# Layer one's expert outputs in the weights' staging area, with another order of the scatters and loads around them

## The edit

Layer one's first 64 of 78 outputs get a place each: the weights' staging area, which is moved to the end of the scratch space and is free once the weights are split. The other 14 have a ring of five. The row ids get a column per block. GpSimd scatters all inputs of the second group before any output. SyncE, and not GpSimd, loads the first group's outputs, from its step 18 of the second group on. The Toeplitz loads that fall on the second group's early outputs are made after those are scattered. VectorE combines the first group's tiles from step 16 (before: 8) and prepares the convolution's input in two batches of eight tiles (before: four of four).

```diff
-XS_RING, YS_RING, XN_RING, YG_RING, XNT_RING = 6, 6, 4, 8, 3
+XS_RING, YS_RING, XN_RING, YG_RING, XNT_RING = 6, 5, 4, 8, 3
+EARLY = 2 * E * HID // D - NB
...
-        rowid = sb("rowid", [P, YS_RING], I32)
+        rowid = sb("rowid", [P, G * NB], I32)
...
+        w1st = scratch(E * HID)
+        w2st = scratch(E * HID)
+
+        early0 = tview[:, used[0] - 2 * E * HID:used[0]].rearrange("p (n c) -> p n c", c=D)
...
+        late = lambda n: n - NB - EARLY
+
+        def wait_for_place(eng, n):
+
+            if NB + EARLY + YS_RING <= n < G * NB:
+                eng.wait_ge(s_yst[late(n) % YS_RING], 16 * (late(n) // YS_RING))
...
-            return ysb[:, n % YS_RING, :] if n < G * NB else ysb1[:, last(n), :]
+            if n >= G * NB:
+                return ysb1[:, last(n), :]
+            if n < NB:
+                return early0[:, EARLY + n, :]
+            return early0[:, n - NB, :] if n < NB + EARLY else ysb[:, late(n) % YS_RING, :]
...
-            if t == 0:
+            if t == 0 and g == 0:
+                eng.wait_ge(s_yfirst, 16 * NB)
+            if t == 0 and g:
+                eng.wait_ge(s_yearly, 16 * EARLY)
                 for r in range(YS_RING):
-                    eng.wait_ge(s_yst[r], 16 * len([n for n in range((q + 1) * NB) if n % YS_RING == r]))
+                    eng.wait_ge(s_yst[r], 16 * len([n for n in range(NB - EARLY) if n % YS_RING == r]))
...
+        TD = 2 * T_PLACES * TC // ((ROUNDS - 2) * ROUND)
+        late_toeplitz = lambda c: c < EARLY_TOEP.stop and c + TD > EARLY_TOEP.start
+        LATE = [c for c in range(0, T_PLACES * TC, TD) if late_toeplitz(c)]
...
+            FIRST_LOAD = 18
...
+                        if toeplitz and FIRST_LOAD <= r * ROUND + u < FIRST_LOAD + TG:
+                            outputs_of_tile(sp, 0, 0, r * ROUND + u - FIRST_LOAD)
                         if toeplitz and not start and not end and u % 2 == 0:
                             c = (r - 1) * (ROUND // 2 * TD) + u // 2 * TD
-                            load_toeplitz(c, TD, c, s_toep)
+                            if not late_toeplitz(c):
+                                load_toeplitz(c, TD, c, s_toep)
...
             expert_io(0, 1, toeplitz=True)
+            sp.wait_ge(s_yearly, 16 * EARLY)
+            load_toeplitz(LATE[0], TD * len(LATE), LATE[0], s_tlate)
             load_outputs(0, range(TG // 2))
...
-            done_dmas = 0
-            for i in range(NB):
-                upto = min(TG * TOP_K, 5 + i)
-                scatter(0, 1, range(done_dmas, upto))
-                done_dmas = upto
-                scatter_outputs(0, 0, i)
-            for i in range(NB):
-                if 0 <= i - 3 < TG:
-                    outputs_of_tile(pool, 0, 0, i - 3)
-                scatter_outputs(0, 1, i)
+            scatter(0, 1, range(TG * TOP_K))
+            for g in range(G):
+                for i in range(NB):
+                    scatter_outputs(0, g, i)
...
-                    if not layer and not first(n, YS_RING):
-                        act.wait_ge(s_yst[n % YS_RING], 16 * (n // YS_RING))
+                    wait_for_place(act, n)
...
-                    if not first(n, YS_RING):
-                        dve.wait_ge(s_yst[n % YS_RING], 16 * (n // YS_RING))
-                    V.tensor_copy(rowid[:, n % YS_RING:n % YS_RING + 1], xs[:, n % XS_RING, 2 * D:].bitcast(I32)).then_inc(s_rowid, 1)
+                    V.tensor_copy(rowid[:, n:n + 1], xs[:, n % XS_RING, 2 * D:].bitcast(I32)).then_inc(s_rowid, 1)
...
-            LOAD_TIME = 8
-
-            BATCH_TILES = 4
-            assert LOAD_TIME + BATCH_TILES + TG <= NB
+            LOAD_TIME = 16
+
+            BATCH_TILES = 8
+            assert LOAD_TIME + TG + 2 + BATCH_TILES // 2 <= NB
...
-                    if step >= 2:
+                    if 2 <= step < 2 + BATCH_TILES // 2:
...
-                            pe.wait_ge(s_toep, 16 * (ROUNDS - 2) * ROUND // 2)
+                            pe.wait_ge(s_toep, 16 * (T_PLACES * TC // TD - len(LATE)))
+                        if d == LATE[0] and g == 0:
+                            pe.wait_ge(s_tlate, 16)
```

More of the change, by code:

```diff
@@ L176, in scratch @@
             return tview[:, used[0] - n:used[0]]
[L178 to L182, removed]
         kramp = scratch(LENGTH)
@@ L198, in macaron_kernel @@
         b2f = scratch(D)
+        w1st = scratch(E * HID)
+        w2st = scratch(E * HID)
+        early0 = tview[:, used[0] - 2 * E * HID:used[0]].rearrange("p (n c) -> p n c", c=D)
+        w1chunk = lambda k: w1st.rearrange("p (e k q) -> p e k q", e=E, k=HC)[:, :, k, :]
+        w2chunk = lambda k: w2st.rearrange("p (e k c) -> p e k c", e=E, k=HC)[:, :, k, :]
+        w1part = lambda s, k: w1p[s][k].rearrange("p (e q) -> p e q", e=E)
+        w2part = lambda s, k: w2p[k].rearrange("p (e s c) -> p e s c", e=E, s=2)[:, :, s, :]
+        EARLY_TOEP = slice((used[0] - 2 * E * HID) // LENGTH, -(-(used[0] - 2 * E * HID + EARLY * D) // LENGTH))
         w1b = kexpf[:, NB * ROW // 2:NB * ROW // 2 + E * HID]
@@ L274, in macaron_kernel @@
         s_ydone = sems("s_ydone", G)
+        s_yfirst = sem("s_yfirst")
+        s_yearly = sem("s_yearly")
+        s_tlate = sem("s_tlate")
         s_last = [sems(f"s_last{g}_", TG // 2) for g in range(G)]
@@ L350, in load_toeplitz @@
                 sp.dma_start(toep[:, bass.ds(place, count), :], src[:, bass.ds(channel, count), :]).then_inc(signal, 16)
-            TD = 2 * T_PLACES * TC // ((ROUNDS - 2) * ROUND)
+            FIRST_LOAD = 18
             def expert_io(layer, g, toeplitz=False):
@@ L486, in scatter_outputs @@
                     pool.wait_ge(s_rowid, n + 1)
-                    row, signal = rowid[:, n % YS_RING:n % YS_RING + 1].bitcast(U32), s_yst[n % YS_RING]
+                    signal = s_yfirst if g == 0 else s_yearly if i < EARLY else s_yst[late(n) % YS_RING]
+                    row = rowid[:, n:n + 1].bitcast(U32)
                 pool.indirect_dma_start(
```

## The computation

```python
def reference(x, log_dt, B, C, D, W1, b1, W2, b2, Wg, bg):
    x = x + 0.5 * ffn(_layernorm(x), W1, b1, W2, b2, Wg, bg)
    x = x + attn(_layernorm(x), log_dt, B, C, D)
    x = x + 0.5 * ffn(_layernorm(x), W1, b1, W2, b2, Wg, bg)
    return x

def ffn(x, W1, b1, W2, b2, Wg, bg):
    gate_scores = jax.nn.softmax(jnp.einsum('btc,ce->bte', x, Wg) + bg, axis=-1)
    h = jax.nn.relu(jnp.einsum('btc,ech->bteh', x, W1) + b1)
    expert_out = jnp.einsum('bteh,ehc->btec', h, W2) + b2
    topk_scores, topk_idx = jax.lax.top_k(gate_scores, 2)
    top_probs = jax.nn.softmax(topk_scores, axis=-1)
    sel = jnp.take_along_axis(expert_out, topk_idx[..., None], axis=2)
    return jnp.sum(sel * top_probs[..., None], axis=2)

def attn(x, log_dt, B, C, D):      # y[l] = sum over k of kernel[d, k] * x[l - k], plus D * x
    A = -0.5 * jnp.arange(1, 65, dtype=jnp.float32)
    dtA = jnp.exp(log_dt)[:, None] * A[None, :]
    B_bar = jnp.expm1(dtA) / A[None, :] * B
    powers = jnp.exp(jnp.log(jnp.clip(jnp.exp(dtA), 1e-10))[:, :, None] * k_range[None, None, :])
    kernel = jnp.einsum('dn,dnk->dk', C * B_bar, powers)
    ...
```

## Baseline

| | before |
|---|---|
| time, median of 3 runs | 560.99 us (559.78 to 561.11) |
| time of the profiled execution | 560.77 us |
| its span | 559.0 us |
| TensorE (PE) busy | 358.5 us |
| VectorE (DVE) busy | 356.6 us |
| ScalarE (ACT) busy | 264.7 us |
| GpSimd (POOL) busy | 308.8 us |
| first expert matmul of layer one, by the chain | 99.14 us |

### Profiler output for the unedited kernel

One profiled execution on the slowest core, in us unless ns is written; L12 is line 12 of the kernel. 1 busy time (PEld: TensorE's weight loads), 2 busy tenths in 40 slices (PEclk: granted clock), 3 DMA queues, 4 the chain that ended last, 5 costly groups with the idle time before them and its releaser, 6 DMA issues.

```text
span 559.0 us, 17151 instructions
## 1 busy us (share of the span) xinstructions
PE 358.5 (64%) x5970; PEld 339.0 (61%) x5970; DVE 356.6 (64%) x1113; ACT 264.7 (47%) x711; POOL 308.8 (55%) x346
## 2 busy tenths in 40 slices
PE   1410330996677698468887699460399999999400
PEld 0410330985576697468867589460399998999400
DVE  8899787676667547998339876867044443444706
ACT  2411470797676455334542461060177776777300
POOL 3003787677777658624420000577777777777860
PEclk9999999999988988987875555555599999999955
DMA  8997111332322599877337030011333333335517
GB/s 250 400 421 295 53 41 54 93 87 73 82 77 79 143 321 363 247 216 203 109 101 229 2 126 30 31 50 52 95 94 96 98 96 96 98 98 160 166 63 226
DMA packets 77443, 78.47 MB, mean 140 GB/s; under 512 B 9689, under 2 KB 68721, under 8 KB 76849
## 3 DMA queue, kind: packets, MB, share of 16 engines
q1 hardware_dynamic: 66882, 56.50, 33.4%
q0 software_dynamic: 9856, 20.79, 11.0%
q10 hardware_dynamic: 624, 0.08, 0.1%
HBM read 46.06 MB, written 31.28 MB: 138 GB/s over the span
## 4 chain that ended last, share of the span: by engine, by line
issue 27%; PE 26%; POOL 18%; DVE 13%; DMA 10%; ACT 3%; POOLq 1%; SPq 1%; DVEq 0%; ACTq 0%
PE bank L1054 23%; POOL slot_x L474 12%; POOL pair_y L488 5%; DMA xs<-slot_x 3%; DMA slot_x<-xrow,slots 3%; DMA pair_y<-ysb,rowid 3%; PE bank L1105 2%; DVE xa L916 2%; POOLq L79 1%; DMA yg<-pair_y 1%; DVE xm L698 1%; ACT hsplit L590 1%; DVE xm L958 1%; DVE toep L989 1%; DVE hsplit L884 1%
## 5 line engine op out<-in xcount | busy, mean ns | idle before, releaser
L884 DVE SCALAR_TENSOR_TENSOR hsplit<-bank,hsplit 128x512 f16<-128x512 f32 x156 | 107.6, 690 | 112.0 <-ACT hsplit L590 110.8
L1054 PE MATMUL bank<-w2p,hsplit 128*128 x1872 | 135.9, 225 | 31.4 <-DVE hsplit L884 31.2
L474 POOL DMA_INDIRECT slot_x<-xrow,slots x128 | 129.3, 1011 | 39.1 <-issue 32.3
L1054 PE MATMUL bank<-xt,w1p 128*128 128x128 f16 x1872 | 138.6, 227 | 2.3 <-ACT xt L584 0.9
L1054 PEld LDWEIGHTS bank<-w2p,hsplit 128*128 128x128 f16 x1872 | 115.1, 101 | 37.5 <-DVE hsplit L884 36.7
L1054 PEld LDWEIGHTS bank<-xt,w1p 128*128 x1872 | 118.1, 102 | 4.3 <-ACT xt L584 2.6
L590 ACT ACTIVATE hsplit<-bank 128x512 f16<-128x512 f32 x156 | 95.1, 610 | 40.1 <-PE bank L1054 39.1
L488 POOL DMA_INDIRECT pair_y<-ysb,rowid x78 | 76.8, 985 | 58.8 <-ACT ysb L596 32.0
L488 POOL DMA_INDIRECT pair_y<-toep x78 | 81.6, 1046 | 23.8 <-issue 19.8
L584 ACT ACTIVATE xt<-bank 127x256 f16<-127x256 f16 x156 | 60.8, 391 | 39.7 <-PE bank L1105 39.6
L540 ACT ACTIVATE hsplit<-xa,nmr,rstd 128x128 f32<-128x128 f32 x80 | 37.6, 496 | 71.5 <-DVE nmr L687 58.7
(11 more groups left out here) (154 smaller groups left out, 435.8 us busy)
## 6 DMA issues: line engine op xcount, KB each, us to landing
toep<-kern_d SPq DMA_DIRECT2D x16, 896.0 KB
slot_x<-toep SPq DMA_DIRECT2D x4, 2515.5 KB, 17.2
xs<-slot_x SPq DMA_DIRECT2D x78, 64.5 KB
toep<-slot_x SPq DMA_DIRECT2D x78, 64.5 KB
toep<-in_L_ffn_W_dram SPq DMA_DIRECT2D x2, 2048.0 KB, 13.1
toep<-kern_d SPq DMA_DIRECT2D x2, 2048.0 KB, 8.4
toep<-pair_y SPq DMA_DIRECT2D x32, 128.0 KB, 2.7
xa<-in_L_attn_x_dram SPq DMA_DIRECT2D x4, 512.0 KB, 5.8
```

Of the source, the lines that this page charges most:

```text
L474: pool.indirect_dma_start(out=slot_x[layer][g], out_offset=bass.IndirectOffsetOnAxis(ap=slots[:, q, k, t:t + 1].bitcast(U32), axis=0), in_ ...
L884: V.scalar_tensor_tensor(hl[:, n % HRING, :], HB[n % HRING][:, :], 0.0, hh[:, n % HRING, :], ALU.max, ALU.subtract).then_inc(s_hl, 1)
L1054: return nc.tensor.matmul(o, lhsT=a, rhs=b, start=start, stop=stop)
```

## Measured

Run time went down by 4.3%.

The kernel took 535.27 us (534.96 to 537.25, four runs), beside 560.38 us (557.74 to 561.11) for the kernel before. The ratio is 0.9572, with a 95% interval of 0.9536 to 0.9609: 25.1 us less by the medians. 543 us were forecast, with 532 to 555 as the range.

The account below looks back on a forecast made before the run. The first group was taken as held by its output ring and GpSimd's scatters, the second by loads, then VectorE. Gains of 13 + 6 us less about 1 us gave 18 us: 543 us, range 532 to 555.

Parts of the forecast that it names:

- VectorE's wait for the ring goes: Layer one's expert stage, 120 to 180 us: VectorE's 19.8 us wait before row-id copies goes with 64 places and row ids per block.
- A rival: First group, order undone: mixed scatters themselves were the brake; blocks about 2.4 us again, kernel about 555 us or more; no chance given.
- That only some 13 us of that wait would be kept: First group: ScalarE about as busy as VectorE, so 13 us kept, not 20; second group starts near 174 instead of 187.08 us.
- GpSimd lags and catches up: GpSimd does 32 input scatters first, then outputs; at about 1.28 us a scatter it catches up and no longer sets the end.
- The order of the scatters: GpSimd has the second group's 32 input scatters first, then the outputs; the forecast gave this no gain of its own.
- The second group 6 us shorter: Second group: 16 blocks at about 1.9 us, then 50 us plus some waits: about 88 us instead of some 95.
- The late Toeplitz load costs nothing: Three of sixteen Toeplitz loads move behind the last input load, under VectorE's busy tail, at no cost.
- About 1 us given back: Term of the sum: about 1 us of the 13 + 6 us gained up to the convolution is lost again.
- The other side: SyncE's queued output loads and eight-tile batches hold VectorE and TensorE: second group 110 us, kernel about 566 us; slower 0.08.

## Review

### Why the prediction came out right in direction and range, and too small

The main cause of the measured outcome is the places. Before, a block of layer one's first group had to wait for a place in the ring of six until GpSimd had scattered an earlier output, and GpSimd scattered the second group's inputs in between: 46 scatters from 120 to 180 us at 1.28 us each, two for a block that took 2.5 us. With the places the blocks take 1.72 us, and the second group starts at 166.23 instead of 187.08 us: 20.85 us of the 25.65 us by which the convolution starts sooner. With every output put back into a ring of five, and the new order of the scatters and the new schedule kept, the kernel took 559.83 us, a ratio of 0.9978 to the kernel before: the whole gain is gone. (In that kernel the new order does harm of its own: the sixth output waits 26.40 us for a scatter behind the 32 input scatters.) But the places need the other two parts: with the old order and the old schedule they gave a ratio of 0.9898, and the full change 0.9572.

The forecast added up 13 us from the first group and 6 us from the second, less 1 us behind the convolution's start: 18 us. In the traces these terms are 20.85, 4.8 and +0.25 us, 25.9 us in all.

- **VectorE's wait for the ring goes: right.** VectorE stood 19.8 us in 60 before its row-id copies; after, none. A rival was that GpSimd's mixed order of input and output scatters was the brake by itself. It fell: with places and the mixed order the first group ran as fast as with the change (475 and 473 matmuls from 120 to 150 us).
- **That only some 13 us of that wait would be kept, as ScalarE was busy about as long as VectorE: the step that failed.** It set the second group's start near 174 us, and it came at 166.23 us: the term was 20.85 us and not 13. ScalarE did set the pace after, busy 30.00 of 30 us, but at 1.72 us a block. From 120 to 180 us before it was busy 43.5 us for 24 blocks, 1.81 us each: by that 16.5 of 60 us would have gone, and the second group would have started near 170 us (estimate: 39 blocks, 0.09 us each later than measured). So about half of the miss is that ScalarE's busy time was read as its floor; the rest, from 16.5 down to 13 us, rests on no row. VectorE's 1.77 us a block was a sum of spans that overlap as well: it was busy 18.34 + 20.18 = 38.5 us there, not 42.4. The pace could be read from the trace of the kernel before, from the starts of ScalarE's relus while the ring was not yet full, 1.69 to 1.70 us apart:

```profile
105.96 0.60 ACT L590 ACTIVATE hsplit<-bank 128x512 f16<-128x512 f32 x1
...
107.65 0.62 ACT L590 ACTIVATE hsplit<-bank 128x512 f16<-128x512 f32 x1
...
109.35 0.65 ACT L590 ACTIVATE hsplit<-bank 128x512 f16<-128x512 f32 x1
...
111.04 0.67 ACT L590 ACTIVATE hsplit<-bank 128x512 f16<-128x512 f32 x1
```

After the change ScalarE's operations start 0.16 to 0.48 us apart, a block's five in 1.70 us. The Trainium skill, in "ScalarE: Activation LUTs", section "What ACT_TABLE_LOAD costs", gives 186 ns + 0.833 ns an element, 93 ns more for a pointer operand and 93 ns of overlap back to back. By that an exponential of 256 elements with a pointer scale takes an estimated 0.40 us, as the trace shows it (0.40 us from its start to the next), and the block's five 1.82 us, where the trace has 1.72.
- **GpSimd lags and catches up: right.** It scattered its first output at 137.17 us, after the 32 input scatters, one each 1.28 us, and in the second group it waited for ScalarE's outputs again.
- **The order of the scatters: not priced on its own, and it is worth about as much as the schedule.** With the second group's input scatters mixed with the first group's output scatters again, the kernel took 547.76 us: TensorE waited 12.73 us at the start of the second group for inputs not yet scattered.
- **The second group 6 us shorter, as its first 16 blocks take 1.9 us each, paced by loads, and VectorE paces the rest: near in size (4.8 us), right in which engine limits each half, a little off in each.** In the first half blocks wait for rows behind Toeplitz loads (stretches of 6.04, 7.31 and 7.37 us in the chain of waits); VectorE's splits of the first and the seventeenth block lie at 167.74 and 201.87 us, 2.1 us a block. The rest, from there to the reversal, took 55 us, where the forecast had 50 and some waits, 88 in all; the chain is VectorE's from 217.91 to 255.5 us. What the forecast didn't see is what the new schedule is for. With the old schedule beside the places and the new order the second group became longer than before: the kernel took 549.64 us, with 101.2 us from the copy of `kinv`, in the group's second step, to the reversal, against 93.2 us before and 88.4 us with the change. VectorE stood 8.76 us at step 8 for outputs of the first group, whose last scatter GpSimd issued at 185.56 us. Four batches instead of two alone cost 1.06% (540.25 us), combination from step 8 alone 1.21% (541.38 us).
- **The late Toeplitz load costs nothing: right.** It was issued at 241.82 us and landed 11.6 us later, ahead of the reversal at 256.85 us.
- **"About 1 us given back" behind the convolution's start: not there.** 276.5 us were left before, 276.25 us after.
- **The other side, that output loads queued behind Toeplitz loads hold VectorE and the kernel takes about 566 us, didn't come.** VectorE waited 1.7 us for output loads from 180 to 260 us.

### What to carry to other kernels

A ring that one engine fills and a slow one empties ties all engines to the slow one: give the outputs places of their own in memory that is dead at that time, and the slow engine may finish later, as long as nobody needs its work sooner. Then look for who reads that work next, and move this reader back by the backlog: here the order of the scatters and the new schedule each brought a gain on top of the places, and the more so with the other in place. For the size of the gain, take an engine's floor from the starts or ends of its operations in a stretch where it has no pause, and not from spans that overlap; such a stretch can stand in the trace of the kernel before, ahead of the point where the ring fills.

### What the runs showed of the hardware

ScalarE's spans grow as long as it works without a pause. The same exponential of 128 x 256 has a mean of 559 ns from 120 to 180 us before and 916 ns from 120 to 150 us after; with the change one takes 0.51 us at 104.90 us and 1.12 us at 149.91 us, while the next operation starts 0.40 us after it each time. The output copy of 128 x 128 stands at 0.28 us with time to spare and at 0.89 us in the full stretch. Per block the ends come 1.72 to 1.73 us apart.

The Trainium skill, in "Perfetto Trace Analysis", section "DVE / Act Engine Instruction", says that a span begins when the instruction starts in the engine's arithmetic and ends when its writes are acknowledged. ScalarE's spans here don't fit that well, as up to four lie over one another, and the measurement decides: the mean of a ScalarE operation in a full stretch is not the time for which it keeps the engine.
